# A float32r three-pass output projection, with the attention result parked in DRAM, in a fused decoder layer

## The edit

- Output projection: the context is rounded to float32r on ScalarE (`ctx_hi`), its remainder made by VectorE from PSUM (`ctx_lo`), and `Wo` is split likewise once, in steps 1 to 6. Each head is then three float32r matmuls where it was one float32 matmul. The keys are turned before the queries, and the queries wait for `ctx_split`.
- `x1` rows are stored to DRAM tile by tile, read back late in attention into the slots in which mixing keeps their transposes, and read again during mixing for the residual. This frees the SBUF that the split `Wo` takes. The loads of `Wh`, `wg_w` and `before` move to attention's end and to mixing.
- Prologue: the second half of the rounding of the value weights and both of their subtractions move past the barrier into attention's first step; three evictions of `cw` are reordered; the stores of `cw` all come after the barrier; the filler matmuls at its end go from 70 to 45.

```diff
@@ program
-            prologue(nc, a, scratch, mem, banks)
-            attention(nc, a, scratch, mem, banks)
+            with nc.sbuf_tensor("wo_raw", [P, NH, D], F32, side="right") as wo, \
+                    nc.sbuf_tensor("x_block", [P, TILES * D], F32, side="right") as x_block:
+                mem["wo"], mem["x1_flat"] = wo, x_block[:, :]
+                prologue(nc, a, scratch, mem, banks)
+            with nc.sbuf_tensor("wo_parts", [P, 2, NH, D], F32R, side="right") as wo_parts, \
+                    nc.sbuf_tensor("ctx_parts", [P, 2, GW], F32R, side="right") as ctx_parts:
+                mem["wo_parts"], mem["ctx_parts"] = wo_parts, ctx_parts
+                attention(nc, a, scratch, mem, banks)
...
@@ prologue, sync, scalar, vector, tensor
-            sp.wait_ge(cw_by_act, NH // 8)
-            sp.wait_ge(cw_by_dve, NH // 8)
-            store_cw(sp, scratch, mem, 0)
...
             high(2, 0)
-            high(2, 1)
-            for i in (4, 6, 7):
+            for i in (4, 6):
...
-            for i in (1, 3, 5):
...
-            for k in range(KD):
-                dve.wait_ge(split_hi, 5 + k)
-                low(2, k)
+            halve_cw(3)
+            halve_cw(5)
+            halve_cw(7)
...
-            keep_running(nc, mem, banks[CW_BANKS[2]], 70)
+            keep_running(nc, mem, banks[CW_BANKS[2]], 45)
@@ attention, sync
+            def keep(t):
+                wait(sp, x1_ready, t)
+                dst = mem["x1_rows"][t - 1] if isinstance(t, int) else mem["x1_rows"][bass.ds(t - 1, 1)][0]
+                src = slots[:, TILES - 1, :] if isinstance(t, int) and t == TILES else h_sb
+                sp.dma_start(dst, src).then_inc(x1_stored, 16)
+            def back(q, n=RING):
+                sp.wait_ge(x1_stored, 16 * (q * RING + n))
+                sp.dma_start(slots[:, q * RING:q * RING + n, :],
+                             mem["x1_rows"][q * RING:q * RING + n].rearrange("t p d -> p t d")).then_inc(mem["x1_back"][q], 16)
...
+            store_cw(sp, scratch, mem, 0)
             store_cw(sp, scratch, mem, 1)
+            sp.wait_ge(mem["cw_stored"], 16 * 2 * NC)
+            sp.wait_ge(wv_split, 3)
             tokens(1)
...
@@ attention, tensor
                         wait(pe, normed, s - 1)
-                        wait(pe, ctx_copied, s - 3)
                         wait(pe, kT_copied, s - 2)
...
                         last.then_inc(k_turned, 1)
+                        wait(pe, ctx_split, s - 3)
+                        for j in range(G):
+                            last = nc.tensor.transpose(bank_t0[:, j * P:(j + 1) * P], src[:, j * HD:(j + 1) * HD], ident[:, :])
+                        last.then_inc(q_turned, 1)
...
                         for j in range(G):
-                            nc.tensor.matmul(bank_o[:, 0:D], ctxT[:, j * P:(j + 1) * P], wo[:, g * G + j, :],
-                                             start=g == 0 and j == 0, stop=False)
+                            for m, (c, w) in enumerate(((ctx_hi, wo_hi), (ctx_hi, wo_lo), (ctx_lo, wo_hi))):
+                                nc.tensor.matmul(bank_o[:, 0:D], c[:, j * P:(j + 1) * P], w[:, g * G + j, :],
+                                                 start=g == 0 and j == 0 and m == 0, stop=False)
@@ attention, scalar
-                        nc.scalar.activation(ctxT, bank_t0[:, :], ACT.Copy, scale=0.5).then_inc(ctx_copied, 1)
+                        nc.scalar.activation(ctx_hi, bank_t0[:, :], ACT.Copy, scale=0.5).then_inc(ctx_copied, 1)
...
+                        if isinstance(s, int) and 1 <= s <= ST:
+                            if s == 1:
+                                act.wait_ge(mem["cw_stored"], 16 * 2 * NC)
+                            nc.scalar.activation(wo_hi[:, (s - 1) * G:s * G, :], wo[:, (s - 1) * G:s * G, :], ACT.Copy).then_inc(wo_high, 1)
+            nc.scalar.activation(w_split[:, 2, 0, 1, :], wv_raw[:, 1, :], ACT.Copy).then_inc(wv_high, 1)
@@ attention, vector
+            wv_down(0, 0, NH * HD)
...
+                    if has(s0, g, 3):
+                        wait(dve, ctx_copied, s - 2)
+                        nc.vector.scalar_tensor_tensor(out=ctx_lo, in0=bank_t0[:, :], scalar=0.5, in1=ctx_hi.bitcast(F32),
+                                                       op0=ALU.mult, op1=ALU.subtract).then_inc(ctx_split, 1)
                     if has(s0, g, 0):
                         wait(dve, k_proj, s + 1)
...
+                            nc.vector.tensor_tensor(wo_lo[:, i * G:(i + 1) * G, :], wo[:, i * G:(i + 1) * G, :],
+                                                    wo_hi[:, i * G:(i + 1) * G, :].bitcast(F32), ALU.subtract).then_inc(wo_split, 1)
@@ mixing, sync and tensor
+            sp.dma_start(mem["wg"][:, :, :], a["wg_w"].rearrange("(k p) n -> p k n", p=P)).then_inc(small_loaded, 16)
+            sp.wait_ge(mem["x1_stored"], 16 * TILES)
+            for q in range(CHUNKS):
+                sp.dma_start(mem["x1"][:, q * CH:(q + 1) * CH, :],
+                             mem["x1_rows"][q * CH:(q + 1) * CH].rearrange("t p d -> p t d")).then_inc(mem["x1_loaded"][q], 16)
+            sp.wait_ge(v_ready, TILES)
+            sp.dma_start(before, a["before"].partition_broadcast(P)).then_inc(small_loaded, 16)
+            sp.wait_ge(small_loaded, 16 * 8)
...
+                    if t % RING == 0:
+                        pe.wait_ge(mem["x1_back"][t // RING], 16)
```

More of the change, by code:

```diff
@@ L53 @@
 GN_EPS = 1e-3
-KEPT0 = 9728
+KEPT0 = 9600
 ARENA = KEPT0 + 2848
@@ L141, in program @@
         mem["cw_stored"] = ctx.enter_context(nc.semaphore("cw_stored"))
-        mem["wg_loaded"] = ctx.enter_context(nc.semaphore("wg_loaded"))
+        mem["wh_loaded"] = ctx.enter_context(nc.semaphore("wh_loaded"))
+        mem["x1_stored"] = ctx.enter_context(nc.semaphore("x1_stored"))
+        mem["x1_back"] = [ctx.enter_context(nc.semaphore(f"x1_back{q}")) for q in range(CHUNKS)]
+        mem["x1_loaded"] = [ctx.enter_context(nc.semaphore(f"x1_loaded{q}")) for q in range(CHUNKS)]
+        mem["wv_loaded"] = ctx.enter_context(nc.semaphore("wv_loaded"))
         mem["ctx_loaded"] = ctx.enter_context(nc.semaphore("ctx_loaded"))
@@ L147, in program @@
             mem["qk_bias"] = qk_bias
-            prologue(nc, a, scratch, mem, banks)
-            attention(nc, a, scratch, mem, banks)
+            with nc.sbuf_tensor("wo_raw", [P, NH, D], F32, side="right") as wo, \
[6 more added lines that the diff above has]
+                attention(nc, a, scratch, mem, banks)
+            for name, shape in (("wo", [P, NH, D]), ("x1_row", [P, TILES, XD]), ("wg", [P, KD, D])):
+                mem[name] = ctx.enter_context(nc.sbuf_tensor(name, shape, F32, side="right"))
+            mem["x1"] = mem["x1_row"][:, :, 0:D]
             mixing(nc, a, mem, psum)
@@ L203, in prologue @@
         loaded_blk, loaded_entry_w, loaded_sink = sem("loaded_blk"), sem("loaded_entry_w"), sem("loaded_sink")
-        loaded_raw = [sem(f"loaded_raw{i}") for i in range(3)]
+        loaded_raw = [sem(f"loaded_raw{i}") for i in range(2)] + [mem["wv_loaded"]]
         loaded_wo, loaded_const = sem("loaded_wo"), sem("loaded_const")
@@ L394, in _, with halve_cw @@
                                            op1=ALU.add, accum_out=one[0]).then_inc(ck_sumsq, 1)
+            def halve_cw(i):
+                dve.wait_ge(cw_ready, i + 1)
+                nc.vector.tensor_scalar(cw[:, 2 * i * D:2 * (i + 1) * D], banks[CW_BANKS[i]][:, :], 0.5, None,
+                                        ALU.mult).then_inc(cw_by_dve, 1)
+            halve_cw(1)
             dve.wait_ge(ck_inv, 1)
@@ L499, in carve @@
         return mem["arena"][:, cursor[0] - n:cursor[0]]
+    wv_raw = mem["arena"][:, 0:KD * NH * HD].rearrange("p (k n) -> p k n", k=KD)
+    v_sb = [carve(GW) for _ in range(ST)]
+    shifted = heads(carve(G * NK), G)
+    e_sb = heads(carve(G * NK), G)
+    p_loc = carve(G * S)
+    cw_t = carve(D)
+    x_res = carve(D)
+    h_sb = carve(D)
+    x_t = carve(D).rearrange("p (k n) -> p k n", k=KD)
+    assert cursor[0] <= KD * NH * HD
+    cursor[0] = KD * NH * HD
     qk_b = carve(2 * GW)
@@ L505, in attention @@
     qT = carve(GW)
[L506 to L510, removed]
     p_comp = carve(PC + NH)
     pcT = carve(P)
[L513 to L516, removed]
     assert cursor[0] <= KEPT0
@@ L521, in attention @@
     sinkT = carve(P)
-    w_split, wo, x1, ident = mem["w_split"], mem["wo"], mem["x1"], mem["ident"]
+    w_split, ident = mem["w_split"], mem["ident"]
+    wo, wo_hi, wo_lo = mem["wo"], mem["wo_parts"][:, 0], mem["wo_parts"][:, 1]
+    ctx_hi, ctx_lo = mem["ctx_parts"][:, 0], mem["ctx_parts"][:, 1]
+    slots = mem["x1_slots"]
     x_hi, x_lo = mem["x_parts"][:, 0], mem["x_parts"][:, 1]
@@ L620, in _ @@
                 load_raw(sp, a, mem, "gateT", k)
+            sp.wait_ge(summed_sq, STEPS)
+            back(1)
+            sp.wait_ge(sin_part, STEPS)
+            sp.wait_ge(cos_part, STEPS)
+            back(0)
```

(49 more changed lines are left out.)

40 lines of the change are left out of this document (18 added, 22 removed).

## The program it belongs to

```python
# attention: 16 heads of 128, sequence of 64
q  = rope(rmsnorm(x @ Wq + bq));   lk = rope(rmsnorm(x @ Wlk + blk));   lv = x @ Wlv + blv
entries = softmax(x @ Wc + bc over blocks of 16) . x                 # 4 entries of a sequence
ck, cv  = rope(rmsnorm(entries @ Wk + bk)), entries @ Wv + bv
ctx_c = softmax([q.ck, q.sink_k]) . [cv, sink_v];   ctx_l = softmax(causal q.lk) . lv
x1 = layernorm(x + (0.5 * (ctx_c + ctx_l)).reshape(B, S, 2048) @ Wo + bo)   # the output projection
# mixing: scores of x1 @ Wh against ctx @ Wh, summed over the batch, times decay; gate relu(x1 @ wg_w)
x2 = layernorm(x1 + W * Y @ wo_w)
# feed-forward: shared expert and the best 2 of 8 routed experts
out = layernorm(x2 + routed + shared)
```

## The kernel as it stood

| what | value |
|---|---|
| median of 3 runs | 923.84 us (917.93 to 924.43) |
| the profiled execution: its own time, its span | 915.91 us, 913.0 us |
| busy, share of the span: TensorE (PE) | 94% |
| VectorE (DVE) / ScalarE (ACT) / GpSimd (POOL) | 65% / 60% / 65% |
| granted TensorE clock, mean | 0.989 |

### One profiled run, no edit

How to read it: one execution, slowest core, us unless ns; L and a number is a source line. 1 busy time by engine, 2 the same in 40 slices (tenths; PEclk the granted TensorE clock), 3 DMA queues, 4 the chain that set the end, 5 groups by cost and what they waited for, 6 DMA issues and landing times. The chain is left out here.

```text
span 913.0 us, 19107 instructions
## 1 busy us (share of the span) xinstructions
PE 854.9 (94%) x5866; PEld 714.7 (78%) x5872; DVE 591.0 (65%) x1517; ACT 548.0 (60%) x1965; POOL 590.5 (65%) x777
## 2 busy tenths in 40 slices
PE   2979999999999999999999999998889988899994
PEld 1767888888888888888888888886776767699982
DVE  5766677676666676776766767765374667455546
ACT  0546676667766766767676667665344656266643
POOL 3068877878787878787878787784071277234433
PEclk9999999999999999999999999999999899999998
DMA  9750012022021020220220201512530012234436
GB/s 315 283 184 7 31 36 65 0 64 58 6 64 51 13 64 5 58 64 0 64 58 6 64 29 34 124 26 97 139 122 1 12 53 84 86 96 127 129 126 209
DMA packets 56960, 69.65 MB, mean 76 GB/s; under 512 B 5702, under 2 KB 51446, under 8 KB 56022
## 3 DMA queue, kind: packets, MB, share of 16 engines
q1 hardware_dynamic: 50070, 58.23, 22.6%
q0 software_dynamic: 3472, 9.35, 2.8%
q10 hardware_dynamic: 3376, 1.54, 0.6%
HBM read 37.61 MB, written 31.50 MB: 76 GB/s over the span
## 5 line engine op out<-in xcount | busy, mean ns | idle before, releaser
L630 PE MATMUL psum<-w_split,x_parts 128*128 128x512 f32 x1152 | 296.6, 402 | 2.6 <-PEq L197 2.6
L630 PEld LDWEIGHTS psum<-w_split,x_parts 128*128 128x128 f32 x1152 | 209.1, 190 | 40.6 <-issue 2.7
L889 POOL TENSOR_TENSOR arena<-arena,rot_s 128x256 f32<-128x256 f32 x128 | 156.8, 1246 | 96.6 <-issue 63.1
L766 ACT ACTIVATE arena<-arena 128x128 f32<-128x128 f32 x512 | 151.5, 299 | 31.8 <-DVE arena L849 21.9
L900 POOL TENSOR_TENSOR stats<-stats 128x8 f32<-128x8 f32 x64 | 128.2, 2004 | 5.0
L904 POOL TENSOR_TENSOR arena<-arena,stats 128x1024 f32<-128x1024 f32 x64 | 122.2, 1909 | 5.0
L661 PE MATMUL psum<-wo,arena 128*128 128x256 f32 x512 | 121.3, 380 | 1.4 <-ACT arena L759 1.4
L744 ACT ACTIVATE arena<-psum 64x128 f32<-64x128 f32 x256 | 69.3, 271 | 72.0 <-PE psum L678 69.7
L661 PEld LDWEIGHTS psum<-wo,arena 128*128 128x128 f32 x512 | 92.3, 190 | 11.7 <-ACT arena L759 1.8
L766 ACT ACTIVATION_READ_ACCUMULATOR arena<-arena 128x1 f32 x512 | 96.8, 189 | 0.0
L797 DVE TENSOR_TENSOR arena<-arena 128x512 f32<-128x512 f32 x64 | 44.3, 692 | 70.5 <-POOL arena L889 70.5
(11 more groups left out here) (277 smaller groups left out, 1668.3 us busy)
## 6 DMA issues: line engine op xcount, KB each, us to landing
routed_rows<-wds_raw SPq DMA_DIRECT2D x17, 1032.0 KB, 7.2
arena<-routed_rows SPq DMA_DIRECT2D x39, 129.0 KB
x<-in_x SPq DMA_DIRECT2D x1, 2048.0 KB, 9.1
wo<-in_Wo SPq DMA_DIRECT2D x1, 2048.0 KB, 16.1
arena<-in_Wq SPq DMA_DIRECT2D x1, 2048.0 KB, 20.8
arena<-in_Wlk SPq DMA_DIRECT2D x1, 2048.0 KB, 17.3
arena<-in_Wlv SPq DMA_DIRECT2D x1, 2048.0 KB, 7.5
cw_scratch<-x SPq DMA_DIRECT2D x8, 256.0 KB, 4.0
```

The costliest lines, as they stand in the source:

```text
L630: last = nc.tensor.matmul(bank[:, :], xs[:, k, :], w_split[:, i, part, k, g * GW:(g + 1) * GW], start=n == 0, stop=n == 5)
L766: last = nc.scalar.activation(squares[:, h * HD:(h + 1) * HD], qk_b[:, h * HD:(h + 1) * HD], ACT.Square, accum_out=ss[:, h:h + 1])
L889: last = nc.gpsimd.tensor_tensor(halves(part[:, i]), halves(src[:, i, :, 0:ROT])[:, :, ::-1, :], mem["rot_s"][:, i, :].rearrange("p (a b) ...
```

## Forecast, written ahead of the run

TensorE was taken to bound attention. Projection -21, prologue -2, VectorE's delay +2, and Wo splitting, drain and last loads +3 summed to -18 us, so about 905 us; range 895 to 916.

## Measured

New time over old: 1.0039, so close to no change.

The changed kernel took 922.93 us (median of 20 runs, 917.05 to 925.96), the kernel before 919.99 us (20 runs, 914.26 to 924.43). The ratio is 1.0039, 95% interval 1.0020 to 1.0058: slower by 0.4%, where about 2% faster was forecast. The profiled execution of the changed kernel took 925.19 us, its span is 923.3 us at a mean granted clock of 0.972. It lies 10.3 us above the profiled one of before, while the medians lie 2.9 us apart, so some of what follows is the difference of two single executions; the text says where.

A forecast was written before the change was run, and what follows sets the result against it.

The forecast's parts named there:

- TensorE bounds attention: Attention's steady part: TensorE has no idle time, so time taken from it comes off the end 64 times if VectorE's work stays hidden.
- The projection falls from 1.73 to 1.40 us a step: Output projection: twelve float32r matmuls at 0.117 us replace eight matmul instructions, 0.33 us a step, 21 us less over 64 steps.
- The remainder leaves VectorE 0.35 us later and costs next to nothing, 1 to 3 us: Attention's steps: the context's remainder takes VectorE 0.69 us; the next tile's split just stays in time; 1 to 3 us allowed.
- Splitting Wo, the drain and the last loads cost 3 us together: First steps, drain and mixing: splitting Wo, longer chain of copy, remainder and projection, and last loads together add about 3 us.
- Reading x1 back is hidden: Attention's drain: reading x1 back lies there and should be hidden; no cost of its own in the sum.
- The prologue gives 2 us net: Prologue: barrier some 3.5 us sooner, but the first step takes the value-weight work back beside TensorE; net gain 2 us.
- The strongest way to the other side: Attention's steps: VectorE slips until queries wait for the remainder, 23 us more, 947 us; slower by over 1% given 0.06.

## Review

### Why the prediction was wrong

**The main cause.** The forecast was 21 us less for the output projection, 2 us less for the prologue, 2 us more for a delay of VectorE and 3 us more for everything else, 18 us less in all and about 905 us. The kernel took 922.93 us. TensorE's own work fell nearly as forecast, and the preparations of the three passes gave it back where they had no room. The low parts of Wo, made by VectorE at the end of steps 3 to 6, reached TensorE 1.64 to 1.92 us late four times, 7.4 us; with the same instructions one step earlier the kernel took 0.9944 of before instead of 1.0039. The remainder of the context cost 3.3 us in the steady part and 5.8 us in the drain, partly through the clock; without it (the output then lacks the low pass of the context) the kernel took 0.9898. With the low parts a step earlier and no remainder it took 905.96 us, ratio 0.9847. That this lies on the forecast's 905 us says nothing for the forecast, which had both preparations in it.

**TensorE bounds attention.** Right, and still so with three passes, but with hardly any room behind it. The changed kernel's tile of four steps took 35.34 us against 36.14 us, 0.20 us a step where 0.33 us was forecast. The passes gave 0.29 us; 0.06 us went to a later start of the scores, and 0.04 us to the matmuls that project keys and values, which ran that much longer. TensorE was shown 99.7% busy from 300 to 500 us all the same. The Trainium skill, page "Trainium Kernel Development and Optimization", section "Performance Expectations", calls matmul busy time a bad metric for the distance to the limit, because matmuls are pipelined; the trace agrees, since this share hides a wait ahead of the scores (in the step shown above 0.47 us between two groups that were 0.31 us apart before).

**The projection falls from 1.73 to 1.40 us a step.** The step was mis-sized: it measured 1.52 us. The twelve matmuls do follow each other every 0.117 us, but I had taken ten intervals of such a dozen and left its first out. In the changed kernel the first starts at 407.40 and the second at 407.61, 0.21 us later. Some of this came back just ahead: the dozen starts 0.35 us behind the start of the transposes before it (L691 at 407.05), where the float32 projection at 406.16 started 0.43 us behind its own. From the timeline of the kernel before:

```profile
405.73 0.60 PE L651 MATMUL psum<-ident,arena 128*128 128x128 f32 x4
```

So the passes brought 0.29 us of the 0.33 us. With the float32 projection put back and all else of the change kept a tile took 36.28 us, and with three passes and no remainder 35.12 us: 0.29 us a step, 16 us over the 56 steps between the sixth score group and the third last.

**The remainder leaves VectorE 0.35 us later and costs next to nothing, 1 to 3 us.** This step failed by its path; its size in the steady part was near, 3.3 us. The delay itself was smaller: the bias on the keys starts 1.90 us behind the start of the twelve matmuls that project keys and values, instead of 1.67 us, 0.23 us later. The queries did not wait in the steady part, and the split of the next tile, done at 409.66, was in time. But I had followed the delay only to that split. It also went through the biased keys to ScalarE, whose squares and three copies stand in one row before the scores: the copy of the turned queries ended at 409.09, and the scores, for which TensorE was ready at about 409.23 (0.31 us behind L720), started at 409.39. In the mean of the steady steps they started 0.06 us late. With the keys biased first and the remainder behind them the tile fell to 35.12 us, the same as with no remainder. Another 2 us over the 56 steps, which I hadn't priced, went to the projection of keys and values: 2.87 us instead of 2.83 us a step, also with the float32 projection put back. Which part of the change does it, no run tells.

**Splitting Wo, the drain and the last loads cost 3 us together.** This step failed, and by the most: the low parts of Wo alone and the drain alone each cost more than these 3 us. The first five steps after the first scores took 10.7 us more, some 2.8 us of them by a lower clock in this execution. I had counted the work (four instructions on each of two engines) and not asked when its result is needed: each low part is made at the end of the step right before the projection that reads it. Of the 10.7 us, 7.8 us went with the one-step shift. In what is left, ScalarE's rounding of a part of Wo (1.05 us) stands ahead of its copy of the turned queries, and TensorE waits 1.12 us for that copy ahead of one score group.

The drain took 6.4 us more. Its chain got one link longer, TensorE stood idle for 1.66, 2.09, 1.26 and 1.41 us within 18 us (in the kernel before for 1.18, 0.72, 1.26 and 0.69 us), and the clock fell from 2.4 to 1.2 GHz in between: 0.73 of full speed in the mean from 625 to 650 us, where the kernel before was at 1.00. The Trainium skill, page "TensorE: Matmul & The Clock Gate", section "HAM oscillation — how this bites in real kernels", describes this for one long wait behind each burst of matmuls: the slow clock comes back and the next burst starts slow. The trace agrees in that, with several shorter waits and matmuls between them. With filler matmuls in those four gaps the clock stayed at 1.00, the drain lost 4.5 of its extra 6.4 us, mixing 3.7 of its extra 3.8 us, and the kernel took 0.9958 of before with no other edit.

**Reading x1 back is hidden.** Open. With the projection in float32 and the hand-over through DRAM kept the kernel took 0.9983 of before (0.9958 to 1.0009), but this sum hides two sides: its first scores came 4.3 us sooner, by the prologue, and its drain and mixing took 1.6 and 3.2 us more. No run takes the reading back away alone. Mixing took 2.7 to 3.8 us more in all profiled runs that hand over through DRAM but one, and 37.4 us, as before, in the one with the filler. In the longer ones TensorE waits longer for a load of the context matrix (1.84 to 2.62 us, against 1.68 us before and 1.71 us with the filler), and the clock falls once more. Why the load lands later there wasn't tried and stays open.

**The prologue gives 2 us net.** Near: attention began 4.8 us sooner, the first scores came 3.2 us sooner.

**The strongest way to the other side** was a slip of VectorE in every step until the queries wait for the remainder, 23 us. It didn't happen: the queries didn't wait. The kernel came out slower by a sum of smaller waits.

### What to carry to other kernels

A cheaper form of an operation brings preparation. Price not only its work but its deadline: look up in the trace when each consumer needs the result, and put the preparation a step ahead of that. A delay on an engine that isn't the bottleneck must be followed through every engine behind it until it meets the bottleneck or dies; 0.23 us on VectorE came out as 0.06 us a step at TensorE in the mean, 0.16 us in the step shown, with ScalarE between them. And where a pipeline drains, price each added link twice, once for itself and once for the clock that TensorE can lose by the idle time.

### What the runs showed of the hardware

A dozen float32r matmuls of 256 columns with a new weight each run at 0.117 us from start to start, but the first interval, behind float32 transposes, was 0.21 us.

VectorE's subtraction of two SBUF operands and GpSimd's products, which read SBUF too, held each other up. In the changed kernel VectorE took 2.29 us for 128 x 2048 elements while GpSimd computed nothing, so 1.7 us would be right for 128 x 1536 (an estimate by that row). It took 3.14 us beside a pair of GpSimd's products, which took 1.43 us: 1.7 and 1.43 together. The other way round, GpSimd's pair took 3.49 us beside two VectorE instructions, and the low part of Wo in the middle of it, 128 x 1024, took 1.76 us where 1.15 us would be right by the same row. From the timeline of the kernel after:

```profile
50.96 1.43 POOL L968 TENSOR_TENSOR arena<-arena,rot_s 128x256 f32<-128x256 f32 x2
...
78.39 1.23 DVE L918 TENSOR_TENSOR arena<-arena,rot_c 128x1024 f32<-128x1024 f32 x1
...
78.39 3.49 POOL L968 TENSOR_TENSOR arena<-arena,rot_s 128x256 f32<-128x256 f32 x2 [3.62 <-issue]
...
79.53 1.76 DVE L932 TENSOR_TENSOR wo_parts<-wo_raw,wo_parts 128x1024 fp32r<-128x1024 f32 x1
```

The Trainium skill, page "SBUF — State Buffer", section "Terms", says that the two engines share one pair of ports, held for a whole instruction, and that the other one is blocked meanwhile. The trace agrees: if each waits for the whole instruction of the other, the turns would be VectorE to 79.6, a product of 0.72 us to 80.3, the low part of Wo to 81.5 and the second product to 82.2 us; the rows end at 81.29 and 81.88 us. Side by side at full speed they would have ended at 80.7 and 79.8 us. So some 0.6 us of TensorE's wait for each low part of Wo (1.64 to 1.92 us) were GpSimd's.

The clock fell by idle time spread over gaps: four gaps of 1.26 to 2.09 us within 18 us, with matmuls between them, went with a clock of 0.73 in the mean, and 102 small matmuls in the same places kept it at 1.00. The gaps don't settle it alone. The run with the keys biased first had nearly the same gaps and 0.83 in only one of two stretches of 10 us. The run with the float32 projection had the gaps of the kernel before (1.15, 0.72, 1.26 and 0.69 us), and its clock still fell to 0.83 from 635 to 645 us, where that of the kernel before stayed at 1.00.
